# Moving work at four seams of a fused convolution and expert kernel: the last chunk's inverse, filling matmuls, the query weights' split and two DMA waits

**Profile.** The page is one execution under the profiler, slowest core; times in us unless marked ns, Lnnn a source line. Parts: engine busy times, 40 slices in busy tenths (PEclk is TensorE's granted clock), DMA queues, the critical chain, the costliest instruction groups (busy, mean ns, idle before and its releaser), DMA issues.

```text
span 916.0 us, 15462 instructions
## 1 busy us (share of the span) xinstructions
PE 811.7 (89%) x5395; PEld 586.2 (64%) x5395; DVE 698.9 (76%) x1645; ACT 597.9 (65%) x970; POOL 265.4 (29%) x290
## 2 busy tenths in 40 slices
PE   5654759999999997899999999999999999998554
PEld 4553629878999986445545555555454489998544
DVE  5997958997899974478888888888885577776553
ACT  5886956752454452477878787878786678886424
POOL 3335037650365555002121212121212222211300
PEclk9886969999999988899999999999999999999976
DMA  6558976600232211734343444344425067776199
GB/s 195 141 153 223 232 174 215 213 26 1 88 124 79 73 62 61 255 116 139 128 139 128 139 139 139 135 139 139 139 79 177 10 222 268 272 250 221 31 389 360
DMA packets 65912, 142.35 MB, mean 155 GB/s; under 512 B 9498, under 2 KB 39438, under 8 KB 60588
## 3 DMA queue, kind: packets, MB, share of 16 engines
q1 hardware_dynamic: 46684, 92.16, 30.6%
q0 software_dynamic: 13280, 38.93, 14.2%
q10 hardware_dynamic: 5872, 10.29, 2.9%
HBM read 76.15 MB, written 69.46 MB: 159 GB/s over the span
## 4 chain that ended last, share of the span: by engine, by line
PE 71%; DVE 7%; DMA 6%; issue 3%; ACT 2%; POOL 2%; SPq 0%; ACTq 0%; POOLq 0%; DVEq 0%
PE banks L1572 23%; PE banks L1550 23%; PE banks L1482 6%; PE banks L1474 3%; DMA out_dram<-planar 3%; PE banks L1421 3%; PE banks L1356 2%; PE banks L1348 2%; PE banks L1529 2%; DVE hi L982 2%; PE banks L1587 2%; PE banks L1413 1%; DVE m L989 1%; DMA rows<-slot_rows 1%; ACT planar L829 1%
## 5 line engine op out<-in xcount | busy, mean ns | idle before, releaser
L1572 PE MATMUL banks<-h_hl,w_hl 128*128 128x512 f16 (+1 forms) x1344 | 252.3, 326 | 1.8 <-DVE y L1265 1.6
L1550 PE MATMUL banks<-x_hl,w_hl 128*128 128x512 f16 (+1 forms) x1344 | 253.3, 327 | 0.0
L622 POOL DMA_INDIRECT token_y<-y_rows,number x88 | 100.7, 1144 | 405.4 <-DVE y_rows L1289 381.1
L1248 DVE TENSOR_TENSOR h_hl<-h,h_hl 128x512 f16<-128x512 f32 (+1 forms) x200 | 114.9, 575 | 106.0 <-ACT h L775 102.9
L1572 PEld LDWEIGHTS banks<-h_hl,w_hl 128*128 128x128 f16 x1344 | 126.7, 98 | 95.2 <-issue 6.0
L1550 PEld LDWEIGHTS banks<-x_hl,w_hl 128*128 128x128 f16 x1344 | 128.1, 99 | 80.4 <-issue 1.5
L773 ACT ACTIVATE h_hl<-banks,unit_all 128x512 f16<-128x512 f32 x128 | 99.5, 778 | 89.6 <-PE banks L1550 87.5
L775 ACT ACTIVATE h<-banks,unit_all 128x512 f32<-128x512 f32 x128 | 98.6, 770 | 0.0
L610 POOL DMA_INDIRECT slot_rows<-ut,slot x56 | 58.3, 1042 | 69.6 <-DVE slot L1105 56.2
L1482 PE MATMUL banks<-wv,fc 128*128 128x256 f32 x288 | 71.4, 379 | 0.0
L773 ACT ACTIVATE h_hl<-banks,unit_free 128x208 f16<-128x208 f32 x96 | 50.5, 526 | 24.5 <-PE banks L1550 16.8
(11 more groups left out here) (186 smaller groups left out, 1515.8 us busy)
## 6 DMA issues: line engine op xcount, KB each, us to landing
w_hl<-w_kept SPq DMA_DIRECT2D x24, 1024.0 KB, 5.1
w_raw<-in_w SPq DMA_DIRECT2D x16, 1024.0 KB, 6.6
w_kept<-w_hl SPq DMA_DIRECT2D x16, 1024.0 KB, 9.4
slot_rows<-ut POOLq DMA_DIRECT2D x8, 1590.0 KB, 26.2
work<-in_x SPq DMA_DIRECT2D x18, 512.0 KB, 3.9
token_y<-ut POOLq DMA_DIRECT2D x6, 1536.0 KB, 7.2
y_in<-token_y SPq DMA_DIRECT2D x18, 512.0 KB, 8.6
out_dram<-planar ACTq DMA_DIRECT2D x18, 512.0 KB, 6.0
```

Source lines behind the costliest of these rows:

```text
L622: pool.indirect_dma_start(out=token_y[:, :], out_offset=bass.IndirectOffsetOnAxis(number[s % KEEP][0:tile_p, j:j + 1], 0), in_=y_rows[s % ...
L1248: dve.tensor_tensor(lo_part, whole, hi_part, ALU.subtract).then_inc(h_lo, 1)
L1550: last = pe.matmul(o, w1_hl[b][:, wp, u, f * P:(f + 1) * P], x_hl[s % 2][:, xp, u, 0:width(s)], start=n == 0, stop=n == 5)
L1572: last = pe.matmul(banks[:, 3 + u, 0:width(s)], w2_hl[b][:, wp, f, u * P:(u + 1) * P], part[:, hp, 0:width(s)], start=f == 0 and wp + hp = ...
```

**Timings so far.**

| What | Value |
|---|---|
| time, median of 3 runs (lowest to highest) | 917.73 us (916.22 to 918.79) |
| the profiled execution: time, span | 917.71 us, 916.0 us |
| TensorE, VectorE, ScalarE, GpSimd busy | 89%, 76%, 65%, 29% of the span |
| granted TensorE clock 75 to 100 us, 115 to 130 us, 130 to 145 us | 0.67, 0.74, 0.69 of full speed |
| last chunk's transposes back, at 79.53 us | 1.94 us, behind 2.14 us in which TensorE was idle |
| first transposes of the magnitudes, at 87.14 us | behind 5.66 us in which TensorE was idle |
| last sums against the table end | 121.06 us (120.62 plus 0.44) |
| 20 filling matmuls in the gating stage, at 336.49 us | 4.25 us |
| load of the third chunk of the wave basis | from 126.98 us, 4.36 us |

**Reference program.**

```python
def _conv(fuse, Wq, bq, Wv, bv, ...):
    a = abs(fuse); q = floor(255 * (a - a.min()) / (a.max() - a.min()))   # per channel
    FQ = abs(ifft2(ifftshift(fftshift(fft2(q)) * mask_of_few_low_frequencies)))
    query = conv1x1(FQ, Wq, bq)            # its maxima make the mask
    value = conv1x1(fuse, Wv, bv)
    return value + value * mask

x = x + _conv(layernorm_over_channels(x), ...)
t = tokens(x)
# experts: argmax of the gate, capacity 1440 rows each
buf = zeros(E, 1440, D).at[idx, pos].set(layernorm(t), mode='drop')
h = relu(buf @ w1 + b1)                    # 256 -> 1024, eight experts
y = (h @ w2 + b2)[idx, pos] * prob * kept
out = from_tokens(t + y)
```

**Change tried.** It has five parts. The last chunk's reciprocal goes ahead of a pass for the least magnitudes on VectorE, and the normalising of that chunk goes ahead of keeping the chunk before it on ScalarE. Ten matmuls whose result nobody reads go ahead of the last chunk's transposes back, and thirty behind them. The split of the query weights and the copy of the value weights go from ahead of the wave chain to behind it, with a wait in ScalarE's first squares, whose second output lies over the raw weights. SyncE's load of the second expert's first weights, with the store of the first expert's, goes ahead of its wait for the scattered rows. The wait for the scattered tokens of the first 24 steps, with the two reads of tokens behind it, goes from within the loop over the free steps to behind that loop.

```diff
+            load_w1(1)
             sp.wait_ge(placed, PLACED * NCH)
...
             for s in range(FIXED):
-                if s % EXPERT_STEPS == 0:
+                if s and s % EXPERT_STEPS == 0:
                     load_w1(s // EXPERT_STEPS + 1)
...
             for s in range(FIXED, STEPS - 2):
                 load_rows(s + 2)
                 load_free_weights(s - FIXED + 2)
-                if s == FIXED + E:
-                    for b in range(2):
-                        sp.wait_ge(y_out[b], written_to(FIXED + E, b))
-                    for k in range(SURE):
-                        load_y(k, k, None)
-
+            for b in range(2):
+                sp.wait_ge(y_out[b], written_to(FIXED + E, b))
+            for k in range(SURE):
+                load_y(k, k, None)
...
-            unrolled(NCH, 2, [(0, keep_x), (1, x_deviation), (2, keep_f), (1, x_normalised)])
+            unrolled(NCH, 2, [(0, keep_x), (1, x_deviation), (1, normalised_last), (2, keep_f), (1, normalised_else)])
...
                 act.activation(work_uc[m][:, :, :], banks[:, 0:2, :], ACT.Square).then_inc(squared, 1)
+                if k == 0:
+                    act.wait_ge(const_v, CONST_V)
...
-            unrolled(NCH, 2, [(1, split_biases), (1, x_sums), (3, greatest), (1, x_gather), (3, smallest),
-                                   (1, x_inverse)])
+            unrolled(NCH, 2, [(1, split_biases), (1, x_sums), (3, greatest), (1, x_gather), (1, inverse_last),
+                              (3, smallest), (1, inverse_else)])
...
-            dve.tensor_copy(wq_hl[:, 0, :, :], w_qv[:, :, 0:C]).then_inc(const_v, 1)
-            dve.wait_ge(const_v, 5)
-            dve.tensor_tensor(wq_hl[:, 1, :, :], w_qv[:, :, 0:C], wq_hl[:, 0, :, :], ALU.subtract).then_inc(const_v, 1)
-            dve.tensor_copy(wv[:, :, :], w_qv[:, :, C:]).then_inc(const_v, 1)
...
                             banks[0:3 * PART, 6, 0:256].bitcast(F16)).then_inc(waves_ready, 1)
+            dve.tensor_copy(wq_hl[:, 0, :, :], w_qv[:, :, 0:C]).then_inc(const_v, 1)
+            dve.wait_ge(const_v, 5)
+            dve.tensor_tensor(wq_hl[:, 1, :, :], w_qv[:, :, 0:C], wq_hl[:, 0, :, :], ALU.subtract).then_inc(const_v, 1)
+            dve.tensor_copy(wv[:, :, :], w_qv[:, :, C:]).then_inc(const_v, 1)
...
+            def warm(times):
+                for _ in range(times):
+                    pe.matmul(banks[:, 0, 0:2 * P], one_half[:, 0:P], one_half[:, :], start=True, stop=True)
...
-            unrolled(NCH, 2, [(0, turn_x), (2, turn_f)])
+            def fill(k, m, over):
+                if k == NCH - 1:
+                    pe.wait_ge(x_kept, NCH)
+                    warm(10)
+
+            unrolled(NCH, 2, [(0, turn_x), (2, fill), (2, turn_f)])
+            warm(30)
```

More of the change, by code:

```diff
@@ L674, in x_deviation, with normalised_last, normalised_else @@
                 deviation(k, m, 0, mv_done, std_done, rstd_done)
-            unrolled(NCH, 2, [(0, keep_x), (1, x_deviation), (2, keep_f), (1, x_normalised)])
+            def normalised_last(k, m, over):
+                if k == NCH - 1:
+                    x_normalised(k, m, over)
+            def normalised_else(k, m, over):
+                if k < NCH - 1:
+                    x_normalised(k, m, over)
+            unrolled(NCH, 2, [(0, keep_x), (1, x_deviation), (1, normalised_last), (2, keep_f), (1, normalised_else)])
             def magnitude(k, m, over):
@@ L901, in split_biases, with inverse_last, inverse_else @@
                     dve.wait_ge(const_v, 4)
-            unrolled(NCH, 2, [(1, split_biases), (1, x_sums), (3, greatest), (1, x_gather), (3, smallest),
-                                   (1, x_inverse)])
+            def inverse_last(k, m, over):
+                if k == NCH - 1:
+                    x_inverse(k, m, over)
+            def inverse_else(k, m, over):
+                if k < NCH - 1:
+                    x_inverse(k, m, over)
+            unrolled(NCH, 2, [(1, split_biases), (1, x_sums), (3, greatest), (1, x_gather), (1, inverse_last),
+                              (3, smallest), (1, inverse_else)])
             dve.wait_ge(ranged, NCH)
@@ L1342, in _ @@
             pe.wait_ge(made, MADE)
+            one_half = ident[:, :].bitcast(BF16)
+            def warm(times):
+                for _ in range(times):
+                    pe.matmul(banks[:, 0, 0:2 * P], one_half[:, 0:P], one_half[:, :], start=True, stop=True)
             def to_tokens(bank, src, count=P):
@@ L1492, in value_last @@
                 value(k, m, (2, 3)).then_inc(v_done, 1)
-            def warm(times):
-                for _ in range(times):
-                    pe.matmul(banks[:, 0, 0:2 * P], one_half[:, 0:P], one_half[:, :], start=True, stop=True)
             def turns(first, last):
@@ L1502, in turns @@
                             stage(s - lag, (s - lag) % 12, None)
-            one_half = ident[:, :].bitcast(BF16)
             turns(0, NCH + 2)
```

**Estimate beforehand.** TensorE is busy 89% of the span, but the change acts at seams where it waits: 0.3 + 0.75 + 3.1 = 4.15 us off 917.73 us gives 913.6 us, range 911.4 to 915.8.

**Outcome.** The kernel now needs 0.92% less time.

The changed kernel took 908.28 us (median of 4 runs, 908.01 to 911.79) against 918.25 us for the kernel before on the same chip: a ratio of 0.9908 (95% interval 0.9884 to 0.9932), 9.2 us less in the spans of the two traces (916.0 to 906.8 us). It is faster, and by more than twice the 4.15 us that I had summed.

A forecast was written before the change was run, and what follows sets the result against it.

The forecast's parts named there:

- 3.1 us go: Tail: last rows' transposes came at 837.89 us instead of 834.79; putting the scattered-token wait behind the loop saves 3.1 us.
- 0.3 us for the earlier reciprocal of the last chunk: End of first stage: reciprocal starts some 0.6 us sooner, but filling matmuls may delay the last transposes, so 0.3 us.
- The wave table's 0.75 us: Before the wave table: moving three weight operations behind it starts the copy of the sums about 0.75 us sooner.
- The rival that I had set against the forecast: Third basis load lands no earlier, filling delays transposes, tail reads delay last weights: about 917 us; within 0.3% 0.19, slower 0.04.
- The early load of the second expert's weights: First weights of the second expert: VectorE looks at them at 374.58 us without having waited, so no gain.

The follow-up runs named there:

- the third buffer: Changed kernel with three wave basis buffers instead of two, the third load not waiting for the first wave: 914.33 us against 921.41 us for the kernel before.
- the tail alone: Kernel before with only the scattered-token wait and the two reads behind it put behind the free-step loop: 920.10 us against 924.11 us, ratio 0.9961.

**Why the prediction was right in its direction and too small in its size.**

**The main cause is the tail, and it was mis-sized.** The queue waited for scattered tokens before it issued the load of the last step's rows, so the transposes of these rows came late, and I counted 3.1 us for that. The stall was 3.15 us (12.64 us from one step's rounding to the next against 9.49). But the matmuls behind it ran in part at the half clock (granted 0.73 and 0.50 in two stretches of 2 us): 24 of them took 3.60 us in place of 2.28. From the 27th step to the first kept sum of the last stage the kernel fell from 37.89 to 33.20 us, 4.69 of the 9.2 us between the two traces, and by 5.21 us in a second pair of traces (38.43 to 33.22). With the put-off wait as the only edit to the kernel before, this stretch was 33.22 us as well, and the whole 3.6 us faster (ratio 0.9961, 0.9938 to 0.9984). The failed step is "3.1 us go": it read the length of the stall and not the slow matmuls right behind it, which the chain of waits of the kernel before showed (12 matmuls in 1.52 us, 12 in 2.08). They do not come in every execution: in a third trace of the kernel before, with four small writes added ahead of gating, the stall was 2.38 us, the clock stayed at 1.00, the 24 matmuls took 2.14 us, and the stretch was 35.46 us, only 2.26 above 33.20.

**The first stage was sized low, for a wrong reason.** I allowed 0.3 us for the earlier reciprocal of the last chunk, fearing the ten filling matmuls. It gave 0.62 us (from that chunk's deviation to VectorE's first operation on the range of the magnitudes 8.25 us before, 7.63 after), and 0.71 us in the second pair. The filling does not matter: without it the same stretch took 7.55 us, since VectorE's passes end the stage.

**The wave table's 0.75 us came as forecast, and then part of it was lost.** With the weight operations moved behind it, the idle time between the last sums and the copy that heads the chain to the wave table fell from 0.82 to 0.03 us, and the first wave came 1.49 us earlier with the first stage's share. But the third load of the wave basis took 4.90 us in place of 4.36, and at gating 1.15 us were left. On a second chip that load took 6.90 us against 4.71, and 1.32 us ahead became 0.84 us behind. The rival that I had set against the forecast named this load, as one that lands no earlier; the sum had given it nothing. The traces show that it landed near the end of GpSimd's eight blanking writes, within 0.3 us of the last one on the first two chips and 1.4 and 2.7 us ahead of it on the third:

| Kernel and chip | first wave, us | third load landed | last blanking write landed | gating begins |
|---|---|---|---|---|
| before, first chip | 125.06 | 131.34 | 131.1 | 214.00 |
| changed, first chip | 123.57 | 130.39 | 130.2 | 212.85 |
| before, second chip | 124.53 | 131.16 | 131.0 | 213.90 |
| changed, second chip | 123.21 | 131.85 | 131.7 | 214.74 |
| before with the put-off wait, third chip | 125.25 | 137.42 | 138.8 | 220.30 |
| changed, second expert's weights loaded late, third chip | 123.76 | 136.46 | 139.2 | 218.36 |

Gating came 81.8 to 82.9 us behind the third wave, which waits for this load, in all six. So the lead at gating is what the load leaves: 1.15 us on the first chip, less than nothing on the second, 1.94 us on the third. I take the blanking writes to be the reason, because the DMA engines are full up to shortly before it lands; no kernel without those writes was run, so that is argued and not shown.

**The early load of the second expert's weights gave nothing that the traces show, as forecast.** TensorE waited 2.65 us for their peaks with the load early and with the load late.

**What the sum lacked altogether was 3.6 us between gating and the third step, and they did not come again with the same change.** With 4.69 us for the tail, 0.62 for the first stage and 0.79 for the wave table the sum would have been 6.1 us and the time 911.6 us, which is still within my 911.4 to 915.8; these 3.6 us carried the result below it. In the changed kernel's first trace TensorE's clock stayed up behind that wait of 2.65 us, where it had fallen in the kernel before. The same changed kernel, run on the second chip, had the fall and took 192.17 us there in place of 187.49; the kernel before took 191.09 and 190.71 us. Ten of eleven traces of all kernels have the fall. On the second chip the change brought 4.1 us in all (ratio 0.9955, 0.9930 to 0.9979): about the size of the sum, but by a larger tail and a front that lost, so that is no proof of its terms and partly luck. What stays open is why all four runs of the change on the first chip were as fast as they were (908.0 to 911.8 us).

**What to carry to other kernels.**

A stall of TensorE can cost slow matmuls behind it besides its own length, as it did in two of three traces here; read both from the chain of waits before sizing what its removal brings. Ahead of counting a gain at the head of a stage, look for transfers there that land when other traffic ends, and not when they are issued. And before a difference of a few microseconds between two traces is credited to an edit, see whether a second trace of the same kernel has it.

**What the runs showed of the hardware.**

- TensorE's granted clock behind the same wait differed between executions of one program: after 2.65 us of waiting, eight transposes took 1.07 us in one trace of the changed kernel and 1.95 us in another, on another chip, 1.79 and 1.95 us in two of the kernel before. The Trainium skill, "TensorE: Matmul & The Clock Gate", section "What's actually happening", states that the activity monitor runs free and does not start anew with a kernel, so that the point of transition varies. These rows agree with it, but no run here isolated its phase.
- A load of 96 KB, issued behind the first wave, took between 4.36 and 10.90 us: 4.36 and 4.90 us on the first chip, 4.70 to 7.69 us in four traces on the second, 10.26 to 10.90 us in four on the third, 10.72 us with the third buffer on the fourth. The eight bulk writes of 1590 KB beside it landed after 25.9 and 26.2 us (medians) on the first chip and after 31.0 to 31.6 us on the third. The chains of work of the tail alone on the third chip and of the third buffer on the fourth:

```profile
127.16 10.26 DMA ut<-in_inv
```

```profile
125.67 10.72 DMA ut<-in_inv
```

The Trainium skill, "DMA: Bandwidth & Descriptors", section "Queues, rings and completion order", states that each DMA engine takes turns between its queues a packet at a time. A small load beside full queues still took up to 10.90 us here.
